# A graph layer on one core: pacing a step's loads and stores by the landed scatters

**Trace summary.** The page is one execution under the profiler, slowest core; times in us unless marked ns, Lnnn a source line. Parts: engine busy times, 40 slices in busy tenths (PEclk is TensorE's granted clock), DMA queues, the critical chain, the costliest instruction groups (busy, mean ns, idle before and its releaser), DMA issues.

```text
span 2242.6 us, 39245 instructions
## 1 busy us (share of the span) xinstructions
PE 2022.8 (90%) x9695; PEld 1262.9 (56%) x9695; DVE 1722.4 (77%) x4320; ACT 1968.1 (88%) x3734; POOL 1699.9 (76%) x1847
## 2 busy tenths in 40 slices
PE   4667999999970399999999999999999999999997
PEld 4666998999970144444444444444444444444443
DVE  3555998999960288888888888888888888888887
ACT  3555998999950399999999999999999999999997
POOL 7762777777656456678888888888888888888887
PEclk9878999999985699999999999999999999999999
DMA  8999998999963223323343444333434443333332
GB/s 329 390 401 350 263 264 235 262 265 259 261 153 27 53 94 112 112 97 112 138 150 140 150 150 148 125 126 134 150 140 150 150 148 125 129 135 145 140 150 76
DMA packets 140617, 388.93 MB, mean 173 GB/s; under 512 B 18651, under 2 KB 52167, under 8 KB 135415
## 3 DMA queue, kind: packets, MB, share of 16 engines
q1 hardware_dynamic: 97367, 319.28, 39.7%
q0 software_dynamic: 34496, 25.72, 8.0%
q10 hardware_dynamic: 8672, 42.93, 4.9%
HBM read 228.70 MB, written 159.15 MB: 173 GB/s over the span
## 4 chain that ended last, share of the span: by engine, by line
ACT 43%; issue 15%; PE 3%; POOL 3%; DMA 1%; ACTq 1%; DVE 0%; POOLq 0%; SPq 0%; DVEq 0%
ACT e L700 25%; ACT t L711 17%; PE ps L1256 2%; DMA xi_nat<-atom_layer_results 1%; POOL z L545 1%; PE ps L1265 1%; PE ps L1238 1%; ACTq L698 1%; POOL rstd L534 0%; POOL message_sums L491 0%; POOL x_ring L508 0%; POOL xj_nat L524 0%; POOL x_ring L515 0%; DVE ug L968 0%; ACTq L715 0%
## 5 line engine op out<-in xcount | busy, mean ns | idle before, releaser
L1256 PE MATMUL ps<-ug,w 128*128 128x512 f32 x2352 | 1145.8, 609 | 13.4 <-DVE ug L968 0.8
L968 DVE SCALAR_TENSOR_TENSOR ug<-t,ps 128x512 f32<-128x512 f32 x1176 | 771.8, 683 | 297.4 <-ACT t L711 283.5
L700 ACT ACTIVATE e<-ps 128x512 f32<-128x512 f32 x1372 | 782.3, 620 | 114.2 <-PE ps L1238 112.4
L1256 PEld LDWEIGHTS ps<-ug,w 128*128 128x128 f32 x2352 | 397.2, 189 | 569.1 <-DVE ug L968 478.8
L711 ACT ACTIVATE t<-e,expb 128x512 f32<-128x512 f32 x686 | 511.2, 753 | 1.6
L711 ACT ACTIVATE t<-e 128x512 f32<-128x512 f32 x686 | 449.3, 655 | 1.6
L491 POOL DMA_INDIRECT message_sums<-comb,rows x196 | 311.5, 1589 | 151.7 <-issue 148.6
L545 POOL TENSOR_SCALAR z<-z,rstd,shift 128x128 f32<-128x128 f32 x768 | 331.2, 448 | 20.3 <-POOL shift L540 20.3
L508 POOL TENSOR_TENSOR x_ring<-x_ring,u 128x1024 f32<-128x1024 f32 x98 | 230.5, 2380 | 93.5 <-DMA x_ring<-in_x_dram 93.5
L524 POOL TENSOR_TENSOR xj_nat<-xj_nat,xi_nat 128x1024 f32<-128x1024 f32 x78 | 184.7, 2368 | 143.6 <-DMA xi_nat<-atom_layer_results 143.6
L515 POOL TENSOR_TENSOR x_ring<-x_ring,brow 128x1024 f32<-128x1024 f32 x98 | 230.9, 2385 | 0.0
(11 more groups left out here) (128 smaller groups left out, 2498.5 us busy)
## 6 DMA issues: line engine op xcount, KB each, us to landing
x_ring<-in_x_dram SPq DMA_DIRECT2D x196, 512.0 KB, 5.9
xj_nat<-message_sums SPq DMA_DIRECT2D x98, 512.0 KB, 4.0
out_dram<-z SPq DMA_DIRECT2D x96, 512.0 KB, 2.6
message_sums<-start_rows ACTq DMA_DIRECT2D x40, 1024.0 KB
atom_layer_results<-z SPq DMA_DIRECT2D x78, 512.0 KB, 3.7
xi_nat<-atom_layer_results SPq DMA_DIRECT2D x78, 512.0 KB, 5.7
srow<-source_rows SPq DMA_DIRECT2D x49, 256.0 KB
message_sums<-z SPq DMA_DIRECT2D x20, 512.0 KB, 24.3
```

The lines of the kernel that those rows point to most:

```text
L700: nc.scalar.activation(e[:, q, h * HALF:(h + 1) * HALF], ps[:, bank(s, q) + h, :], ACT.Exp, **kw).then_inc(s_exp, 1)
L968: nc.vector.scalar_tensor_tensor(out=target[:, q, half], in0=t[:, q, half], scalar=CAP, in1=ps[:, lo + h, :], op0=ALU.min, op1=ALU.max).th ...
L1256: nc.tensor.matmul(ps[:, bank(s, q) + h, :], w, ug[:, q, h * HALF:(h + 1) * HALF], start=bool(s % 2) and apart(s, q, h), stop=True, skip_g ...
```

**Timings so far.**

| | us |
|---|---|
| median of 3 runs | 2238.58 |
| the runs | 2238.57, 2245.79, 2238.58 |
| the profiled execution | 2244.39 |
| its span | 2242.6 |

**Computes.**

```python
xa = ssp(x)
g = rbf @ W_k2f
xi = ssp(xa @ W_i + b_i)
xj_feat = ssp(xa @ W_j + b_j)
pxj = g * xj_feat[idx_j]
xj = segment_sum(pxj, idx_i, num_segments=n_atoms)
m = xi + xj
for l in range(3):
    y = ssp(m)
    m = m + (ssp(y @ W_res1[l] + b_res1[l]) @ W_res2[l] + b_res2[l])
m = ssp(m)
out = layernorm(x + u * x + (m @ W_out + b_out))
```

**Modification.** From step 12 on, SyncE first waits until g - 11 groups of scatters have landed, then issues both loads of x for the next step and both stores of the pair two steps back, one behind the other. Up to step 11 the order is the old one, in which loads and stores alternate and the first half of pair g - 1 is stored in step g. After the last step the stores that are left follow.

```diff
@@ -70,6 +70,9 @@
     DUMP = N + 1
 
     DIRECT = 10
+
+    PACED = DIRECT + 2
+    BEHIND = DIRECT + 1
     LEAD = 3
     ROWS_AT = 20
     CROWS = 16
@@ -365,12 +368,20 @@
             load_srow(1)
 
             for g in range(1, EGROUPS):
-                for q in range(2):
-                    if g + 1 < PAIRS:
+                if g < PACED:
+                    for q in range(2):
                         next_x(g + 1, q)
-                    if q == 0 and g >= 2:
-                        store_xi(g - 2, 1)
-                store_xi(g - 1, 0)
+                        if q == 0 and g >= 2:
+                            store_xi(g - 2, 1)
+                    store_xi(g - 1, 0)
+                else:
+                    sp.wait_ge(s_sc, 16 * ET * (g - BEHIND))
+                    for q in range(2):
+                        if g + 1 < PAIRS:
+                            next_x(g + 1, q)
+                    for q in range(2):
+                        if q == 1 or g > PACED:
+                            store_xi(g - 2, q)
                 if g >= 2:
                     next_edges(g)
                 if g == ROWS_AT - 4:
@@ -378,10 +389,9 @@
                     for r, b in enumerate((b_res1, b_res2)):
                         sp.dma_start(row_value[:, r * NRES:(r + 1) * NRES, :],
                                      b.unsqueeze(0).to_broadcast((128, NRES, F))).then_inc(s_layer, 16)
-            g = EGROUPS - 1
-            store_xi(g - 1, 1)
-            store_xi(g, 0)
-            store_xi(g, 1)
+            for g in range(PAIRS - 2, PAIRS):
+                for q in range(2):
+                    store_xi(g, q)
 
             sp.wait_ge(s_X, UNITS * (PAIRS - 1))
             for q in range(2):
```

**Effect.** New time over old: 1.0118, so slower.

The changed kernel took 2268.32 us (median of 4 runs, 2263.61 to 2272.31), the kernel before 2241.36 us (4 runs): ratio 1.0118, 95% interval 1.0089 to 1.0146. It is slower by 1.2%. The profiled execution took 2268.3 us, its span is 2266.6 us, 24.0 us more than before.

A forecast was written before the change was run, and what follows sets the result against it. The prediction took the chain of 49 scatter groups, on saturated DMA queues, to bound the first part; 0.3 us off each of 39 groups, about 12 us, took 2238.6 us to 2227 us, range 2206 to 2248.

The forecast's parts named there:

- the second part starts only when the last scatter has landed: End of the first part: last landing at 759.9 us, so only faster progress of the 49 scatter groups pays.
- the new wait would bind throughout: SyncE's loads from step 12: step 13's load moves from 223 to about 231 us, step 48's to about 628.
- The forecast's own shift of that load: Load of step 48: from 616.96 to about 628 us, called a shift by two thirds of a step.
- would meet shorter queues: Last scatter of each group: shorter queues at its landing, 0.3 us off each of 39 groups, about 12 us.
- The main line of the prediction: Loads and stores start while GpSimd writes the next group's descriptors; 39 groups save about 12 us, giving 2227 us.
- the strongest way to be slower: Burst ahead of all four scatters: landing 0.6 us later, 39 groups lose 23 us, 2262 us; slower overall 0.20.
- atoms and scatters keep one pace: Loaded stretch of the first part: 11.25 us a step, 11.3 us a group, both living off one saturated resource.
- PE would let the atoms go little faster: Loaded stretch: PE is full, so the atoms can go little faster than about 12 us saved in all.

**Why the prediction was wrong.**

The change makes the kernel slower because the wait lets SyncE's loads and stores go at the moment a group of scatters lands, 0.8 us before GpSimd begins the next group. Its 2 MB then run ahead of most of the four new scatters, and when they are through, the DMA engines have nothing left to fill the wait for the last landing. In the first 6 us of one group GpSimd's queue, which holds the scatters and two gathers, moved 4 of its 640 packets, against 318 of 668 in a group before the change. A group took 11.86 us instead of 11.31 us, and 39 of them in a row cost 21 of the 24 us by which the span grew.

- That the second part starts only when the last scatter has landed, so that the time of a group decides, was right. The time after the start of the last group stayed within 0.8 us, and the last eight groups, after the atoms' end, kept their 9.8 us each.
- That the new wait would bind throughout was right: SyncE waited 281 us for landings, in 35 waits from 240 to 660 us. The load of step 13 went out at 232.2 us, 231 forecast; that of step 48 at 650.2 instead of 628, as each group had grown longer. (The forecast's own shift of that load, from 616.96 to 628 us, is a whole step and not the two thirds that it names.)
- The step that failed: that the last scatter of a group, whose landing is waited for, would meet shorter queues, and a group would take 0.3 us less. It took 0.55 us more. The main line of the prediction had the phase of the burst in mind but not the order on the DMA engines. It gave the burst the time in which descriptors are being written, 7.2 us, as if it were gone by then. In one group it ran to about 9 us; the first scatter landed only from 7.3 us on, and the last landing came at 11.3 us. Before the landing was seen the engines fell idle, down to a share of 0.01 in the last microsecond; their share from 400 to 620 us fell from 0.97 to 0.88. Spread loads and stores had filled just that gap: in a group before the change the last two microseconds had shares of 0.80 and 1.03.
- The case named as the strongest way to be slower, the burst ahead of all four scatters at 0.6 us a group and 23 us in all, is in the main what happened, at 0.55 us and 21 us; the prediction gave all slower outcomes together 0.20. The measured median, 2268.32 us, lies 6 us above the time given for it, partly because the kernel before ran at 2241.36 us beside it.
- That atoms and scatters keep one pace because both live off the saturated DMA engines was half of it: before the change SyncE's loads and stores waited for PE and DVE, 316 us in all from 220 to 660 us, and PE was busy without a gap (60.00 of 60 us). That PE would let the atoms go little faster fits: with the loads and stores let go behind the fourth scatter a group took 11.10 us, and the loads waited 108 us for PE and 99 us for that release.

The runs show the cause, not only the trace. With the wait alone, in the old order of loads and stores, the kernel took 2261.66 us (ratio 1.0074), and the four requests bunched by themselves. The new order without the wait took 2245.67 us (ratio 1.001, no difference). With the changed kernel's 2 MB let go together 0.3 us, 1.2 us and 3.6 us behind the start of a group's first scatter, instead of 0.8 us before it, a group took 13.02, 13.59 and 14.90 us, for the same bytes in the same order; with the last of these the kernel took 2384.63 us (ratio 1.0623). (The 13.59 us are from one execution of a kernel that ran in two ways.) Where the 2 MB fall against the scatters sets the time of a group when they go together. How much goes at once counts too: in the new order without the wait 1.5 MB went out from 1.6 us before a group's start and the other load 3.3 us after it, and nothing was lost. With the loads and stores let go behind the group's fourth scatter, before its landing, the kernel took 2234.36 us (ratio 0.9947): most of the gain that the prediction hoped for lay in a release some 3 us earlier. There one load went out 3.7 us before the next group's start and the rest near it, so less stood ahead of the scatters at once.

Two accounts of the loss agree on all these runs: that the burst delays the scatters, and that a group takes its DMA work, 10.1 to 11.0 us by an estimate from DMA share and time of a group, plus the time in which the engines are empty, about 0.3 us before the change, 1.4 us after it and 4.2 us in the slowest run. No run here separates them.

The Trainium skill, page "DMA: Bandwidth & Descriptors", section "Queues, rings and completion order", has each DMA engine take turns between the queues that it has work for, a whole packet at a time. By that the scatters would have shared the engines with the burst as soon as their packets were there. The trace doesn't bear that out: 4 packets of GpSimd's queue against 465 of SyncE's, 29 an engine, in 6 us, although GpSimd was done with the first scatter's instruction after 1.6 us, and although on nearly empty engines, in the run with the burst at +3.6 us, the first scatter's packets ran 2 to 3 us after its start. It doesn't refute the rule either: whether the packets of the profile are those of the page isn't known, and what holds the scatters back, at the engine or ahead of it, no run here tells apart.

What also stays open: whether the new order of loads and stores adds to the loss of the wait (the intervals of 1.0118 and 1.0074 overlap), and the 2.1 us by which the first groups start later; over the kernel before and the six that were run as experiments, group 0 starts between 220.4 and 223.8 us.

**What to carry to other kernels.**

Where a chain of small, dependent transfers sets the time and large transfers share its queues, a landing is a bad signal for letting the large ones go: they overtake the next link of the chain, and a release in the middle of that link is worse still. Let them go when a link's last descriptor has been written, so that they fill the wait for its landing; here that gave 11.10 us a link against 11.86 us, in part because the large transfers also came apart. And read which queue moved what within one link, by windows of a few microseconds; a mean DMA share of 0.99 doesn't say who waits.

**What the runs showed of the hardware.**

- A burst of 2 MB from SyncE's queue goes with a delay of GpSimd's indirect transfers issued up to some microseconds after it: 4 of 640 packets ran in 6 us, where on nearly empty engines the first scatter's 144 packets ran between 2 and 3 us. Transfers issued before it pass: with the burst at +3.6 us two scatters landed within 5.4 us, the other two only after 11.3 us.
- A semaphore increment that stands by itself in GpSimd's program behind an indirect DMA didn't wait until that DMA was written. Behind the fourth scatter of a group it let SyncE issue at +1.3 us, while that scatter was only begun at +5.7 us. Carried by a memset at the same place it came in order: the memset ended at 463.52 us, and the load was issued at 463.54.
- With that early signal behind the fourth scatter one and the same kernel ran at about 2240 or about 2335 us from one execution to the next; what decides isn't known.
